# Scores of two head groups on the two halves of TensorE's rows, batch loop written out

## The diff under test

A pair of head groups is now issued together: for each half, rows 0 to 63 or 64 to 127 of qT and of k_diag are contracted into the half's own bank. Four heads x 16 features fill exactly those 64 rows. The wait for copied scores is made once for the pair and covers both banks. In layer 1 both bias products follow after both score products. TensorE's batch loop goes through `each_batch`, in which all eight batches are written out; the other engines keep `batches`.

```diff
--- before.py
+++ after.py
@@ -861,19 +861,22 @@
                 t = TPB * b + u
                 pe.wait_ge(q_ready, KD * b + KD)
                 pe.wait_ge(k_diag_ready, KD * b + KD)
-                for g in groups:
-                    wait(pe, scores_copied, GROUPS * t + g - 1)
-                    c = g // 2
-                    at = (c * CHUNK_HEADS + (g % 2) * GROUP) * KEYS
-                    keys = (k_diag[:, slot, at:at + width] if isinstance(slot, int) else
-                            k_diag[:, bass.ds(slot, 1), at:at + width].rearrange("p a n -> p (a n)"))
-                    last = pe.matmul(s_bank[g % 2][:, 0:width], qT[:, c, u * P:(u + 1) * P], keys,
-                                     start=True, stop=not key_bias)
+                for c in sorted({g // 2 for g in groups}):
+                    wait(pe, scores_copied, GROUPS * t + 2 * c)
+                    for half in range(2):
+                        rows = slice(half * GROUP * HEAD, (half + 1) * GROUP * HEAD)
+                        at = (c * CHUNK_HEADS + half * GROUP) * KEYS
+                        keys = (k_diag[rows, slot, at:at + width] if isinstance(slot, int) else
+                                k_diag[rows, bass.ds(slot, 1), at:at + width].rearrange("p a n -> p (a n)"))
+                        last = pe.matmul(s_bank[half][:, 0:width], qT[rows, c, u * P:(u + 1) * P], keys,
+                                         start=True, stop=not key_bias)
+                        if not key_bias:
+                            last.then_inc(scores_ready, 1)
                     if key_bias:
-                        last = pe.matmul(s_bank[g % 2][:, 0:width], ones[:, :],
-                                         bias_rows[:, span(b, KEYS)].unsqueeze(1).to_broadcast([P, GROUP, KEYS]),
-                                         start=False, stop=True)
-                    last.then_inc(scores_ready, 1)
+                        for half in range(2):
+                            pe.matmul(s_bank[half][:, 0:width], ones[:, :],
+                                      bias_rows[:, span(b, KEYS)].unsqueeze(1).to_broadcast([P, GROUP, KEYS]),
+                                      start=False, stop=True).then_inc(scores_ready, 1)
 
             def transpose_probs(t, u, g):
                 wait(pe, low_copied, GROUPS * t + g - 1)
@@ -944,7 +947,7 @@
                     if not is_step(b, 0):
                         norm.tensor(pe, t - 2, u)
 
-            batches(pe, batch)
+            each_batch(pe, batch)
             chip.logits.some(pe, 1, norm)
             transpose_mixed(TILES - 1)
             chip.logits.some(pe, 1, norm)
```

## What the kernel has to compute

```python
def proj(x, W, S):
    return (x @ W.T).reshape(B, S, NHEAD, HEAD_DIM).transpose(0, 2, 1, 3)
q = proj(query, Wq, SQ)
k = proj(key, Wk, SKV)
v = proj(value, Wv, SKV)
scores = jnp.einsum('bhqd,bhkd->bhqk', q, k) / np.sqrt(HEAD_DIM)
scores = scores + attention_bias[:, None, None, :]
probs = jax.nn.softmax(scores, axis=-1)
out = jnp.einsum('bhqk,bhkd->bhqd', probs, v)
out = out.transpose(0, 2, 1, 3).reshape(B, SQ, EMBED)
return out @ Wo.T
```

## The kernel as it stood

| | before |
|---|---|
| median of 3 runs | 1367.5 us (1364.22 to 1373.18) |
| profiled execution | 1374.02 us |
| its span | 1372.3 us |
| PE (TensorE matmul) busy | 1043.0 us (76%) |
| PEld (TensorE weight load) busy | 777.5 us (57%) |
| DVE (VectorE) busy | 796.1 us (58%) |
| ACT (ScalarE) busy | 561.0 us (41%) |
| POOL (GpSimd) busy | 582.6 us (42%) |
| mean granted TensorE clock | 0.859 of full speed |

### Its profile

One profiled execution on the slowest core, in us unless ns is written; L12 is line 12 of the kernel. 1 busy time (PEld: TensorE's weight loads), 2 busy tenths in 40 slices (PEclk: granted clock), 3 DMA queues, 4 the chain that ended last, 5 costly groups with the idle time before them and its releaser, 6 DMA issues. The chain is left out here.

```text
span 1372.3 us, 26577 instructions
## 1 busy us (share of the span) xinstructions
PE 1043.0 (76%) x8492; PEld 777.5 (57%) x8493; DVE 796.1 (58%) x1771; ACT 561.0 (41%) x1319; POOL 582.6 (42%) x738
## 2 busy tenths in 40 slices
PE   5778278895448778850999916799987589997998
PEld 3666068783336666640899802455565467776443
DVE  4576164442564888765455544346653547775876
ACT  2462023341125665634333315556651257773000
POOL 1473604666335776635000062556752157762000
PEclk9986588997759999955999956789997799995999
DMA  3473208872141111137777431000000100000000
GB/s 107 115 186 114 93 23 297 297 264 77 35 144 47 36 47 26 44 133 280 255 257 252 168 87 34 1 1 1 1 1 8 47 5 17 15 18 5 16 23 23
DMA packets 70682, 123.47 MB, mean 90 GB/s; under 512 B 15481, under 2 KB 41859, under 8 KB 70595
## 3 DMA queue, kind: packets, MB, share of 16 engines
q1 hardware_dynamic: 63011, 101.64, 22.4%
q0 software_dynamic: 7584, 20.72, 4.5%
HBM read 52.98 MB, written 24.64 MB: 57 GB/s over the span
## 5 line engine op out<-in xcount | busy, mean ns | idle before, releaser
L303 ACT ACTIVATE xnT<-bank 128x256 f32<-128x256 f32 (+1 forms) x112 | 42.3, 381 | 93.8 <-PE bank L292 93.0
L2412 PE MATMUL bank<-l0f_x_high,l_weights 128*128 128x256 bf16 x256 | 50.7, 316 | 30.1 <-issue 16.9
L2821 POOL DMA_DIRECT2D l_results<-keep x23 | 12.6, 546 | 135.6 <-DVE keep L2924 129.7
L3178 PE MATMUL bank<-l_weights,room 128*128 x552 | 65.1, 273 | 4.2 <-DVE room L3206 2.8
L3166 PE MATMUL bank<-room,xnT 128*128 128x128 bf16 x1104 | 67.8, 223 | 0.0
L3166 PEld LDWEIGHTS bank<-room,xnT 128*128 128x128 bf16 x1104 | 66.0, 100 | 0.3
L882 PE MATMUL bank<-ident,l_weights 128*77 128x128 f32 x256 | 39.0, 293 | 33.7 <-DVE l_weights L1073 28.3
L2244 DVE SCALAR_TENSOR_TENSOR l3f_total<-bank,l3f_share,l3f_total 128x256 f32<-128x256 f32 x112 | 54.2, 484 | 15.6 <-PE bank L2162 12.0
L1784 POOL TENSOR_TENSOR l2x_probs<-l2x_probs,l2x_inverse 128x333 f32<-128x333 f32 x64 | 49.2, 790 | 29.8 <-DVE l2x_inverse L1690 29.8
L2627 PE MATMUL bank<-room,l0r_placed 128*128 128x128 bf16 x936 | 61.4, 224 | 0.0
L3178 PEld LDWEIGHTS bank<-l_weights,room 128*128 128x128 bf16 x552 | 52.6, 98 | 12.3 <-issue 5.3
(11 more groups left out here) (431 smaller groups left out, 3176.4 us busy)
## 6 DMA issues: line engine op xcount, KB each, us to landing
xnT<-l_weights SPq DMA_DIRECT2D x23, 1024.0 KB, 5.0
l0r_placed<-l_weights SPq DMA_DIRECT2D x39, 512.0 KB, 3.6
l0w_staging<-in_L_ffn_weights SPq DMA_DIRECT2D x16, 480.0 KB, 3.8
l_weights<-in_L_ffn_weights SPq DMA_DIRECT2D x16, 384.0 KB, 3.1
room<-in_L_ffn_weights SPq DMA_DIRECT2D x12, 512.0 KB, 5.9
room<-l_rows SPq DMA_DIRECT2D x39, 128.0 KB, 3.2
l_results<-room POOLq DMA_DIRECT2D x39, 128.0 KB, 3.1
xnT<-in_L_ffn_weights SPq DMA_DIRECT2D x8, 512.0 KB, 7.3
```

Source lines behind the costliest of these rows:

```text
L303: act.activation(self.chip.xnT[:, :, span(t, P)], bank[:, 0:DIM].rearrange("p (k n) -> p k n", k=KD), ACT.Copy).then_inc(self.copied, 1)
L2412: last = pe.matmul(self.bank[:, c, branch * width:(branch + 1) * width], self.weights[w][:, at:at + P], x[:, s, k, :], start=(i == 1), sto ...
L3178: last = pe.matmul(bank[:, 2 + u, 0:DIM], h[:, u, c * P:(c + 1) * P], expert_part(split[:, w, :, :], e, KD * hidden_width + c * DIM, DIM), ...
```

## Measured

Change in run time: +0.38%.

| | before | after |
|---|---|---|
| median | 1370.44 us (1363.0 to 1378.09, 37 runs) | 1376.35 us (1364.84 to 1381.13, 37 runs) |
| ratio after / before | | 1.0038, 95% interval 1.0023 to 1.0053 |
| span of the profiled execution | 1372.3 us | 1365.7 us |
| granted clock in that execution | 0.859 | 0.853 |

The change makes the kernel 0.38% slower. It is a small loss, but clear of the noise, and 1376.35 us lies outside the range of the prediction (1349 to 1374). Part of that distance is the starting point: the prediction added up from 1367.5 us, the median of the first three runs, and all 37 give 1370.44. The direction is what counts: 5.9 us slower where 5.5 faster was forecast.

The account below looks back on a forecast made before the run. It took layer 3's stage as nearly filled by TensorE, and layer 1's TensorE and VectorE as waiting for each other. Overlap, shape changes and loop summed to 1367.5 - 8 + 4 - 1 = 1362 us, range 1349 to 1374.

Parts of the forecast that it names:

- only one of four steps of a pair can overlap, 0.26 us: Score products, both attentions: only the first half's second record overlaps the second half's first; 0.26 us per pair, 16.6 us at most.
- two changes of shape cost 0.06 us each: TensorE around each score pair: two changes of array shape at 0.06 us each return 4 us on the pairs that count.
- about one pair per tile counts, 4 us net: Both attentions: other waits hide the rest, so 32 pairs x 0.26 = 8 us saved, 4 us returned by shape changes.
- writing out the loop removes 24 register operations, 1 us: TensorE's batch loop: writing it out removes 24 register operations of 51 ns, saving 1 us.
- The forecast of the slower side: Score pairs: shape changes let the array run empty, 0.25 us on each of 64 pairs, 1384 us; slower by over 1%: 0.10.

## Afterwards

### Why the prediction was wrong

The prediction was 1362 us (1349 to 1374), within 1% of before as the likeliest case. The time stayed within 1%, but moved the other way: ratio 1.0038 (1.0023 to 1.0053), 1376.35 us against 1370.44.

**The main cause.** The loss came with the edit that was counted as a gain of 1 us, the written-out loop of TensorE. That edit alone, with the score products untouched, measured 1.0025 (1.0004 to 1.0046) and 1.0039 (1.0012 to 1.0066) on two chips, 4 to 5 us slower, as slow as the whole change. On one chip its mean time is 1375.8 us and that of the changed kernel 1375.9 (difference 0.1, standard error 1.8), so the row halves, which were to save 4 us, net to nothing.

**What the clock did.** With the halves the granted clock fell: 0.8594 before (33 executions), 0.8559 with the loop written out alone, 0.8478 with the whole change (12 executions each). At two levels of 1.0 and 0.5 that is (1 - 0.8478) x 2 x 1376 = 419 us at 1.2 GHz against (1 - 0.8594) x 2 x 1371 = 386 us before, 33 us more. That the clock fell is measured; what it cost is not. Among the 33 executions of the kernel before, time goes with the clock at 9 us per 0.01. By that rate, which is a correlation and not an experiment, 0.0116 would be 10.5 us and the change would have saved 5 us beside it. Batch by batch the price is smaller: in layer 3 a fall of 3.4 us makes a batch 1.3 us longer (17.25 us, against 15.95 with that wait filled), but in layer 1, where most of the additional falls are (31 to 38 us at 1.2 GHz against 10; layer 3 has 21 to 25 against 18), a batch with a fall at the wait for the exponents takes 20.18 us and one without 20.27. Falls at other places of layer 1 do cost, 1.4 us and more.

That these falls can cost time is shown: with two unused products put into TensorE's wait for the exponents of each batch's second tile, the changed kernel's clock rose to 0.8622 and its ratio to before fell to 0.9948 (0.9925 to 0.9970). But the same products helped the kernel before even more (0.9913), so falls at that wait are not peculiar to the change, and they don't explain the difference between the two kernels.

**How it splits.** By layer, halves in layer 1 alone gave 1.0008 (0.9983 to 1.0032) and in layer 3 alone 1.0077 (1.0045 to 1.0109), both with the loop written out. Beside the loop alone that is 4.2 us gained in layer 1 and 4.1 lost in layer 3 (standard errors 1.3 and 1.7). The gain agrees with batches that are up to 0.7 us shorter and falls that cost nothing there; the loss in layer 3 is seen in no profile.

**Step: only one of four steps of a pair can overlap, 0.26 us.** Too low in itself. It took the halves' records to be executed one half after the other. They start in twos, at 1163.152 and 1163.158, then 1163.515 and 1163.522 us, and from its first record to the next instruction a pair takes 0.72 us instead of 1.04: 0.32 us saved.

**Step: two changes of shape cost 0.06 us each.** Near, and somewhat low: 0.09 us before a pair and 0.01 to 0.10 us behind it in layer 3, by the starts of the matmul records. The weight loads wait longer (0.16 to 0.33 us before, 0.42 behind), but most of that passes while matmuls run. Together with the step above the sum had 0.26 - 0.12 = 0.14 us net per pair, and the traces show 0.12 to 0.22. That it came out so close is luck: two errors of opposite sign.

**Step: about one pair per tile counts, 4 us net.** About right in sum, but not evenly, where no fall disturbs the batches. In layer 1 most batches take 20.2 us instead of 20.9, one as long as before (20.7 to 20.8): there the scores stand ahead of the attended product that VectorE waits for. In layer 3, with the wait filled and the loop written out, the first five undisturbed batches take 15.5 to 15.9 us with halves and 15.7 to 16.1 without: 0.1 to 0.2 us. A stage where TensorE is busy for 93% of the time (102.19 of 110 us) gained almost nothing, though four pairs a batch save some 0.17 us each. Part of it became waiting: in these two kernels TensorE waits for the exponents seven times with halves, 2.8 us, and once without, 0.9 us, in the same 100 us.

**Step: writing out the loop removes 24 register operations, 1 us.** This step failed, and with it the sign of the sum. Undisturbed batches are shorter by up to 0.1 us, as it said, but the kernel with that edit alone is 4 to 5 us slower. Its clock is lower by 0.0024 and 0.0035 (standard errors 0.0012 and 0.0011), 2 to 3 us by the rate above. In one profile three batches of layer 1 carry two falls each and last 3 us longer than the others.

**What was missing.** The sum had no term for the clock, though the profile before gave a mean granted clock of 0.859 and a TensorE already waiting 1.08 us for the exponents. In the changed kernel that wait is 1.20 us, and the halves lowered the mean clock by 0.008 beside the loop alone.

**The forecast of the slower side** named changes of shape that empty the array, 0.25 us per pair. The change was slower, but not for that: with those costs included, a pair is still faster.

**What stays open.** Why the same instructions of TensorE, written out instead of looped, make the kernel slower is not settled. The lower clock would account for about half by the rate above, and other runs speak against it as the whole: with the loop written out and the pair's order changed, but no halves, the clock was not lower than before (0.8608) and the time 1.0014 (0.9992 to 1.0035); with the wait filled, the written-out loop measured 0.9965 (0.9936 to 0.9994) against 0.9913 (0.9886 to 0.9940) with the loop kept, at the same clock (0.8641, 0.8642). The profiles can't find the rest: outside the two attentions, where the kernels do the same work, profiled executions differ by up to 10 us. And the row halves without the written-out loop were never measured.

### What to carry to other kernels

Measure each part of a change by itself, also the one that looks like bookkeeping: here writing out a loop to make room for the optimisation cost 4 to 5 us, as much as the whole change. Before making TensorE faster, look at what it waits for next and at its granted clock: here 0.12 to 0.22 us were saved per pair, the clock fell from 0.8594 to 0.8478, and the kernel lost 0.4%. A fall of the clock is not a loss everywhere: 1.3 us a batch in layer 3, nothing at the same wait in layer 1. Where such a wait of about 1 us stands in a busy stage, unused products that fill it can be worth more than the optimisation: 32 of them over both layers took the kernel 0.35 to 0.9% below before. Judge a change of this size by many executions and their clocks; the two single profiles pointed the wrong way by 6.6 us.

### What the runs showed of the hardware that was not expected

- Two float32 products of 64 rows, each two records, interleave by themselves: first records 6 ns apart, second ones 7 ns apart, although the program issues one product after the other.
- The clock fell in stretches of 3.4 us while TensorE was busy for 2.20 of the 3.40 us before, with one wait of 1.20 us among them; the Trainium skill (TensorE: Matmul & The Clock Gate, What's actually happening) says that the throttled state is the default and activity releases it, which agrees with what filling the wait did (layer 3 from 20.8 to 7.4 us at 1.2 GHz).
- The falls can settle on the batches: 17.1 us apart in layer 3 after the change, and two in each of three batches of 23.9 us in layer 1 with the loop alone.
- The same fall can be free: in layer 1 of the changed kernel a batch takes 20.18 us at a mean clock of 0.92 and 20.27 at 1.00; in layer 3 it takes 17.25 us at 0.90 and 15.95 at 1.00.
- Two changes of the array's shape around a pair of 64-row float32 products cost 0.15 us in the starts of the matmul records (0.09 before, 0.06 behind), while the weight loads stand for 0.16 and 0.42 us.
- At 1.2 GHz a pair of halves takes 1.40 us, 0.79 at 2.4 GHz, and the wait of the weight load behind it 0.82 instead of 0.42 us.
